# A pre-norm attention and feed-forward kernel: lead-in reordered by tile and over two queues, feed-forward weight quantised in other places, output weight loaded later

### Which function is being tuned?

```python
# x: (4, 512, 512) float32; 16 heads of 32; fp8 blocks of 128
x = x + attn(layernorm(x), w_qkv, w_out, q_gamma, k_gamma)
x = x + ffn(layernorm(x), weight)

def attn(x, w_qkv, w_out, q_gamma, k_gamma):
    q, k, v = split(x @ w_qkv)                      # each (4, 16, 512, 32)
    q, k = rmsnorm(q, q_gamma), rmsnorm(k, k_gamma)
    q, k = q * cos + rotate_half(q) * sin, k * cos + rotate_half(k) * sin
    s = where(causal, q @ k.T / sqrt(32), -1e30)
    return (softmax(s) @ v) @ w_out

def ffn(x, weight):                                 # both quantised to fp8 e4m3 and back
    return quant_dequant(x) @ quant_dequant(weight).T
```

### What was edited?

- The input of the first batch is loaded in four tiles, each with its own semaphore; the first part of w_qkv is loaded from ScalarE's queue, and the second and third have a semaphore each. GpSimd clears k_stack before the layer norm's power instead of after it.
- The first projection starts by tile and by block; the third part of w_qkv is split between the copies of that projection. Two tiles of step 2's projection move ahead of step 0.
- The 24 stack copies of step 0 are issued twelve on SyncE's queue and twelve on ScalarE's.
- The four tiles of the feed-forward weight are quantised: two in the lead-in, one in step 0, one in step 2 (before: three and one), and are transposed in steps 0, 0, 1 and 3.
- The output weight is loaded into xh in step 2 and split in step 3 (before: into x1 in step 0, split in steps 1 and 2).

The diff, cut to its core (helpers `stack_rows` and `load_w_qkv` are new):

```diff
@@ -54,6 +54,8 @@
...
 H_AT = ((), (), (0, 1), (2, 3), ())
+WFFN_AT = {(0, 0): 0, (0, 1): 1, (1, 0): 2, (3, 0): 3}
+WFFN_BANK = (3, 2, 3, 3)
@@ -244,8 +248,8 @@
         wq_stage = [prob[:, 3 * i:3 * i + 3, :].rearrange("p a n -> p (a n)") for i in range(3)]
-        wq_stage.append(x1[:, 0:3, :].rearrange("p a n -> p (a n)"))
-        wffn_stage = [x1[:, 3, :], prob[:, 9, :], att[:], v[:, 3].rearrange("p t n -> p (t n)")]
+        wq_stage.append(v[:, 1:4].rearrange("p g t n -> p (g t n)"))
+        wffn_stage = [x1[:, t, :] for t in range(3)] + [q8[:].rearrange("p a n -> p (a n)").bitcast(F32)]
@@ -314,6 +318,21 @@
...
+        def stack_rows(eng, s, hg, rows, src, ready):
+
+            eng.wait_ge(ready, 2 * (s + 1))
+            for r, i in rows:
+                for j in range(HG):
+                    eng.dma_start(f((q_stack, k_stack)[i][r * HD:(r + 1) * HD, hg % 2, j, :]),
+                                  f(src[j * HD:(j + 1) * HD, i, :])).then_inc(s_stack, 16)
+
+        def load_w_qkv(eng, part, done):
+
+            lo, hi = W_PARTS[part]
+            for i in range(G):
+                eng.dma_start(of_groups(wq_stage[i], lo, hi),
+                              of_groups(w_qkv[i * P:(i + 1) * P, :], lo, hi)).then_inc(done[i], 16)
@@ -339,28 +352,29 @@
...
-            q.dma_start(xh[:], x_t[0]).then_inc(s_x, 16)
-            for lo, hi, done in ((0, 1, s_wload), (1, G, [s_wrest] * G)):
-
-                for i in range(G):
-                    q.dma_start(of_groups(wq_stage[i], lo, hi), of_groups(w_qkv[i * P:(i + 1) * P, :], lo, hi)).then_inc(done[i], 16)
+            for t in range(TT):
+                q.dma_start(xh[:, t, :], x_t[0][:, t, :]).then_inc(s_x0[t], 16)
+            load_w_qkv(q, 1, [s_wpart1] * G)
...
             q.dma_start(gamma[:, 1, :], k_gamma.rearrange("(o n) -> o n", o=1).to_broadcast([P, HD])).then_inc(s_tload, 16)
+            load_w_qkv(q, 2, [s_wpart2] * G)
+            q.wait_ge(s_qT, 2)
...
                 q.dma_start(wffn_stage[t], w_ffn[t * P:(t + 1) * P, :]).then_inc(s_wffn_ld, 16)
-            stack(0, 0)
+            stack_rows(q, 0, 0, ((0, 0), (1, 0)), qkT_hi, s_qk_hi)
+            stack_rows(q, 0, 0, ((2, 0),), qkT_lo, s_qk_lo)
...
                     s = 4 * b + hg
+                    if first and hg == 2:
+                        q.wait_ge(s_hT, TT * 2)
+                        q.dma_start(xh[:], w_out.rearrange("(g p) n -> p g n", p=P)).then_inc(s_wout_ld, 16)
...
                         stack(s + 1, (hg + 1) % G)
-                    if first and hg == 0:
-                        q.wait_ge(s_wq_T, G)
-                        q.dma_start(x1[:], w_out.rearrange("(g p) n -> p g n", p=P)).then_inc(s_wout_ld, 16)
                     if first and hg == 3:
-                        q.wait_ge(s_wout_lo, 1)
+                        q.wait_ge(s_wq_T, 3)
@@ -392,12 +406,13 @@
                 s = 4 * b + hg
-                if hg == 1 and first:
-                    pe.wait_ge(s_wffn_lo, G)
                 if first and hg == 0:
-                    pe.wait_ge(s_wffn_lo, 2)
...
                     return
+                if first:
+                    pe.wait_ge(s_wffn_lo, min(s + 1, 3))
+                if s == G:
+                    pe.wait_ge(s_wffn_lo, G)
@@ -548,10 +565,8 @@
...
                 pe.wait_ge(s_wq, (QC + 1) * (t + 1))
-                if t < 2:
-                    pe.wait_ge(s_raw, TT * 2)
                 for g in range(G):
-                    mm = pe.transpose(slot[t][:, g * P:(g + 1) * P], wffn_stage[t][:, g * P:(g + 1) * P], ident[:])
+                    mm = pe.transpose(slot[WFFN_BANK[t]][:, g * P:(g + 1) * P], wffn_stage[t][:, g * P:(g + 1) * P], ident[:])
@@ -565,9 +580,9 @@
...
                         transpose_h(b + 1, t)
-                if first and hg == 0 and k in (2, 3):
+                if first and (hg, k) in WFFN_AT:
                     banks_free(s)
-                    transpose_wffn(k)
+                    transpose_wffn(WFFN_AT[hg, k])
@@ -691,15 +706,15 @@
...
-                    delay = G if first and hg == 0 else 0
-                    for c in range(G * TT + delay):
-                        if more2 and c < G * TT:
+                    early = G * 2 if first and hg == 0 else 0
+                    for c in range(G * TT):
+                        if more2 and c >= early:
                             project(s + 2, (hg + 2) % G, c // G, [c % G])
-                        if c == G + delay and more1:
+                        if c == G and more1:
                             transpose_qk(s + 1)
-                        if c - delay in SCORES_AT:
-                            scores(s, hg, SCORES_AT.index(c - delay))
-                        if c == MAX_AT + delay:
+                        if c in SCORES_AT:
+                            scores(s, hg, SCORES_AT.index(c))
+                        if c == MAX_AT:
@@ -716,17 +731,23 @@
...
                 transpose_h(0, t)
-            pe.wait_ge(s_wlo, G)
-            pe.wait_ge(s_hT_lo, TT)
             for t in range(TT):
-                project(0, 0, t)
+                pe.wait_ge(s_hT_lo, t + 1)
+                if t == 0:
+                    for i in range(G):
+                        pe.wait_ge(s_wlo, i + 1)
+                        project(0, 0, t, [i])
+                else:
+                    project(0, 0, t)
...
             transpose_qk(0)
+            pe.wait_ge(s_raw, TT * 2)
+            pe.wait_ge(s_wlo, G * len(W_PARTS))
             for t in range(2):
-                transpose_wffn(t)
+                project(2, 2, t)
@@ -868,6 +889,8 @@
...
                         act.wait_ge(s_hT, TT * (b + 1))
+                        if b == 1:
+                            act.wait_ge(s_wout_lo, G)
@@ -881,6 +904,10 @@
...
                             copy_qkv(s + 2, (hg + 2) % G, t)
+                            if first and hg == 3:
+                                act.wait_ge(s_wout_ld, 16)
+                                for g in (2 * t - 2, 2 * t - 1):
+                                    act.copy(wout_hi[:, g], xh[:, g]).then_inc(s_wout_hi, 1)
@@ -902,9 +929,6 @@
...
                         ln_apply(b + 1)
-                    if first and hg == 1:
-                        act.wait_ge(s_wout_ld, 16)
-                        act.copy(wout_hi[:], x1[:]).then_inc(s_wout_hi, 1)
@@ -913,24 +937,32 @@
...
+            load_w_qkv(act, 0, s_wload)
...
                 h_hi(0, i)
-            act.wait_ge(s_wrest, 16 * G)
-            for part in (1, 2):
-                for i in range(G):
-                    split_hi(*W_PARTS[part], i)
-            for t in range(TT):
+            act.wait_ge(s_wpart1, 16 * G)
+            for i in range(G):
+                split_hi(*W_PARTS[1], i)
+            for t in range(2):
                 copy_qkv(0, 0, t)
+            act.wait_ge(s_wpart2, 16 * G)
+            for i in range(2):
+                split_hi(*W_PARTS[2], i)
+            copy_qkv(0, 0, 2)
+            for i in range(2, G):
+                split_hi(*W_PARTS[2], i)
+            copy_qkv(0, 0, 3)
             square(0)
+            act.wait_ge(s_wlo, G * len(W_PARTS))
...
                 copy_qkv(1, 1, t)
+            square(1)
             qk_hi(0)
-            square(1)
-            for t in range(2):
-                wffn_split_hi(t)
+            stack_rows(act, 0, 0, ((2, 1), (0, 1)), qkT_hi, s_qk_hi)
+            stack_rows(act, 0, 0, ((1, 1),), qkT_lo, s_qk_lo)
@@ -938,8 +970,11 @@
...
             def ln_stats(b):
-                dve.wait_ge(s_x, 16 * (b + 1))
                 for t in range(TT):
+                    if b == 0:
+                        dve.wait_ge(s_x0[t], 16)
+                    elif t == 0:
+                        dve.wait_ge(s_x, 16 * b)
@@ -1070,8 +1105,7 @@
             def wffn_quant(t):
-                if t == 0:
-                    dve.wait_ge(s_wffn_ld, 16 * TT)
+                dve.wait_ge(s_wffn_ld, 16 * TT)
@@ -1116,12 +1150,17 @@
...
                             normalise(s - 1, k)
-                    if first and hg == 0:
-                        wffn_quant(3)
-                        for t in (2, 3):
+                    if first:
+                        for t in [t for (h, _), t in WFFN_AT.items() if h == hg]:
...
                         ln_shift(b + 1)
+                    if first and hg in (0, 2):
+                        wffn_quant(2 + hg // 2)
+                    if first and hg == 3:
+                        for g in range(G):
+                            dve.wait_ge(s_wout_hi, g + 1)
+                            dve.tensor_tensor(wout_lo[:, g], xh[:, g], f(wout_hi[:, g]), ALU.subtract).then_inc(s_wout_lo, 1)
@@ -1145,26 +1181,28 @@
...
             for i in range(2):
-                dve.memset(q8[:, i, 0:2], 0.0).then_inc(s_qT, 1)
+                dve.memset(mag[:, i:i + 1], 0.0).then_inc(s_qT, 1)
+            def split_lo(part, rows=range(G)):
+                lo, hi = W_PARTS[part]
+                for i in rows:
```

(49 more changed lines are left out.)

### What does the profiler show before the change?

How to read it: one execution, slowest core, us unless ns; L and a number is a source line. 1 busy time by engine, 2 the same in 40 slices (tenths; PEclk the granted TensorE clock), 3 DMA queues, 4 the chain that set the end, 5 groups by cost and what they waited for, 6 DMA issues and landing times.

```text
span 555.0 us, 8955 instructions
## 1 busy us (share of the span) xinstructions
PE 473.1 (85%) x3202; PEld 348.9 (63%) x3202; DVE 395.6 (71%) x1023; ACT 224.8 (41%) x481; POOL 272.2 (49%) x189
## 2 busy tenths in 40 slices
PE   1685677999998999898998999999999886989465
PEld 1684646685866776767585867575867653557344
DVE  5989496766659476889786677878746878665542
ACT  3422145555353525453534444444351351404441
POOL 3067046457392837293918292757555393101340
PEclk9997778999999999999999999999999996999769
DMA  8205142413264031312372221314330313320001
GB/s 297 93 2 154 40 98 89 98 43 92 62 185 118 20 87 29 73 45 68 106 227 57 53 63 39 77 34 122 138 92 1 82 34 77 113 77 2 2 19 57
DMA packets 30252, 43.88 MB, mean 79 GB/s; under 512 B 7296, under 2 KB 10752, under 8 KB 30208
## 3 DMA queue, kind: packets, MB, share of 16 engines
q1 hardware_dynamic: 28112, 40.04, 26.9%
q10 hardware_dynamic: 2096, 3.28, 1.7%
HBM read 13.80 MB, written 4.19 MB: 32 GB/s over the span
## 4 chain that ended last, share of the span: by engine, by line
PE 65%; DVE 22%; ACT 5%; DMA 3%; SPq 2%; issue 2%; POOL 0%; DVEq 0%; ACTq 0%
DVE sp L992 7%; PE gp L436 6%; PE sp L464 6%; PE gp L437 6%; PE gp L438 6%; PE pv L508 6%; PE dn L508 5%; PE tp L488 5%; PE tp L483 4%; SPq L333 2%; PE tp L449 2%; ACT prob L771 2%; DVE qkT_lo L981 2%; DVE ln_st L943 2%; PE gp L382 2%
## 5 line engine op out<-in xcount | busy, mean ns | idle before, releaser
L992 DVE CUSTOM_DVE_ANT_0 sp<-sp,mask_q 128x128 f32<-128x128 f32 (+3 forms) x256 | 121.4, 513 | 55.9 <-PE sp L464 54.0
L771 ACT ACTIVATE prob<-tp 128x512 f32<-128x512 f32 x150 | 82.4, 601 | 75.5 <-PE tp L488 72.5
L436 PE MATMUL gp<-wqkv_hi,hT_hi 128*128 128x384 f32 x256 | 93.0, 363 | 11.5 <-DVE wffn_lo L1090 6.3
L464 PE MATMUL sp<-k_stack,q_stack 96*128 96x128 f32 (+3 forms) x256 | 76.8, 356 | 14.1 <-DVE rowmax L992 8.9
L437 PE MATMUL gp<-wqkv_lo,hT_hi 128*128 128x384 f32 x256 | 88.8, 347 | 0.0
L438 PE MATMUL gp<-wqkv_hi,hT_lo 128*128 128x384 f32 x256 | 88.3, 345 | 0.0
L1289 POOL TENSOR_TENSOR ss<-ss,half_neg 128x32 f32<-128x32 f32 x16 | 87.4, 5463 | 0.6 <-DVE ss L969 0.5
L1299 POOL TENSOR_TENSOR rot<-qk,rope_c 128x512 f32<-128x512 f32 x32 | 40.4, 1282 | 80.6 <-ACT qk L751 79.3
L488 PE MATMUL tp<-q_stack,k_stack 97*128 97x384 f32 (+2 forms) x240 | 69.7, 374 | 0.0
L751 ACT COPY qk<-gp 128x256 f32<-128x256 f32 x64 | 23.9, 374 | 106.3 <-PE gp L438 101.3
L436 PEld LDWEIGHTS gp<-wqkv_hi,hT_hi 128*128 128x128 f32 x256 | 50.4, 197 | 23.7 <-issue 17.4
(11 more groups left out here) (228 smaller groups left out, 858.4 us busy)
## 6 DMA issues: line engine op xcount, KB each, us to landing
q_stack<-qkT_hi SPq DMA_DIRECT2D x128, 64.0 KB, 2.0
k_stack<-qkT_hi SPq DMA_DIRECT2D x128, 64.0 KB, 2.0
q_stack<-qkT_lo SPq DMA_DIRECT2D x64, 64.0 KB, 2.0
k_stack<-qkT_lo SPq DMA_DIRECT2D x64, 64.0 KB, 2.0
x<-in_L_attn_x SPq DMA_DIRECT2D x4, 1024.0 KB, 5.5
out<-x SPq DMA_DIRECT2D x16, 256.0 KB, 2.1
xh<-in_L_attn_x ACTq DMA_DIRECT2D x3, 1024.0 KB, 6.4
prob<-in_L_attn_w_qkv SPq DMA_DIRECT2D x3, 576.0 KB, 7.1
```

The source lines that it names most:

```text
L436: pe.matmul(dst, a_hi[:, i, :], w_hi[:, i], start=(i == 0), stop=False)
L464: mm = pe.matmul(bank[:, lo:lo + width], q_st[:, j, t * P:(t + 1) * P], k_st[:, j, 0:width], start=(i == 0), stop=True, skip_group_check=True)
L771: act.activation(prob[:, v, :], tp[v % 2][:], ACT.Exp, scale=SM_SCALE).then_inc(s_exp, 1)
L992: ins = dve.tensor_tensor_reduce(out=src, in0=src, in1=mask_q[:, N - w:N], scale=1.0, scalar=NEG, op0=ALU.add, op1=ALU.max, accum_out=m[:, ...
```

### How long did it take before?

| | before |
|---|---|
| time, median of 3 runs (lowest, highest) | 557.92 us (557.68, 558.88) |
| profiled execution, its own time | 556.78 us |
| its span | 555.0 us |
| TensorE matmul busy | 473.1 us (85%) |
| VectorE busy | 395.6 us (71%) |
| ScalarE busy | 224.8 us (41%) |
| GpSimd busy | 272.2 us (49%) |
| chain of waits, shares of the span | TensorE 65%, VectorE 22%, ScalarE 5%, DMA 3%, SyncE's issuing 2% |

### Did it help?

The edit saved 2.4% of the run time.

The changed kernel takes 543.82 us (median of 4 runs, 542.37 to 546.96) against 558.21 us (4 runs, 557.68 to 558.88): a ratio of 0.9755, 95% interval [0.9721, 0.9788]. The profiled execution took 542.48 us with a span of 540.7 us, 14.3 us less than the span before.

The account below looks back on a forecast made before the run. The prediction took a single chain of waits in the first 90 us, from layer norm to first scores, as the bound. Its terms, 7.5 - 1 + 7 + 3 - 0.5, gave 16 to 17 us, so 541 us, range 536.5 to 545.5 us.

Parts of the forecast that it names:

- two queues issue side by side and save 7 us: Stack copies of step 0: 24 issues on one queue take 15 us, two queues of twelve about 7.6 us; saves 7 us.
- the first matrix product would start near 12.5 us: Lead-in: input tiles normalised near 11 us, first product near 12.5 us instead of 20.47 us; saves 7 to 8 us.
- needs only one tile: First projection: its first product needs only one input tile and one block, so it starts near 12.5 us.
- the term of 7.5 us: Lead-in gain entered in the sum for the earlier first matrix product, given as 7 to 8 us.
- the square put ahead of the transposed copy: First projection: one square now stands ahead of the transposed copy and costs about 1 us back.
- step 0 gains 3 us: Step 0: the 2.9 us wait for the quantised last feed-forward tile goes, two projection tiles precede the scores; 3 us.
- the moved quantisation costs 0.5 us: Tiles quantised in steps 0 and 2, output weight split in step 3: VectorE time mostly under GpSimd's power; 0.5 us back.
- The wait of 6.3 us for the weight's low part: Step 0: wait for the feed-forward weight's low part lies under the stack copies and brings nothing of its own.
- The other side: Slower, chance 0.03: copy queues share one path, quantisation in steps 0 and 2 delays the next transposes 5 us each; 561 us.

### Why was the prediction nearly right?

The forecast was 541 us with 536.5 to 545.5 us; the kernel took 543.8 us, 14.4 us less than the 558.2 us of before.

The main cause: the 24 small copies that bring queries and keys of step 0 to their partitions were issued one after the other on one queue, 15 us long, and the first scores waited for the last of them; on two queues they take 8.0 us. With all copies on one queue again the changed kernel took 549.85 us instead of 543.82 us, and its first row maximum came 6.5 us later. The second cause: GpSimd cleared k_stack for 3.67 us while VectorE normalised the first input, and VectorE stood still beside it. With the clearing put back there, its four instructions took 5.47 us instead of 1.92 us, the first projection was done 4.4 us later as counted from the statistics, and the kernel took 549.59 us. With both put back it took 554.14 us, so they hold 10 of the 14.4 us.

The two queues give their full worth only with one tile less quantised ahead of step 0. With the two queues alone in the kernel before, VectorE was busy with the third tile until the first row maximum at 56.67 us, and 5.2 us were gained there; in the changed kernel it has that tile behind the first row maxima of step 0, and they begin at 50.49 us. Quantising a tile takes VectorE about 6 us there, so this move is a condition of the gain. What it is worth with all else kept was not tried.

- That two queues issue side by side and save 7 us: right. The scores started 7.3 us earlier for it, of which 6.5 us reached the row maxima, because VectorE was still quantising a weight tile. Scores were forecast at 47 us and began at 48.4 us.
- That the first matrix product would start near 12.5 us, a gain of 7 to 8 us: this step failed. It started at 16.35 us, 4.1 us earlier than before. The prediction took the input's tiles to be normalised near 11 us (they were at 14.4 us), from a load that before was there at 5.8 us; cut into four loads, and with weights loaded on a second queue beside it, its last tile came at 9.7 us, and the statistics ended 2.1 us later than before (10.4 against 8.3 us). With the weights behind the input on one queue it came at 6.7 us, with one load for the whole input at 6.5 us. The other part of the miss is in "needs only one tile": the program has the statistics of all four tiles ahead of the one power that scales them, and TensorE transposes all four tiles (from 13.17 us on) before the first product. So 5.9 us pass between the end of the statistics and the first product, and with the input there at 6.5 us the product still started at 15.0 us, with its last tile there at 6.7 us at 13.5 us.
- The sum hardly suffered, and that was luck, because of something the prediction left out: TensorE went from the transposes into the projection without a pause, and ran it at full clock from the start (0.34 us a product), where before it idled first and ran the first tile at half clock (0.52 us a product). The last copy of the first projection came 6.05 us earlier (25.11 against 31.16 us), so the term of 7.5 us measured 6 us. That the missing pause alone does this is not shown: in the profile of the changed kernel with all copies on one queue there was none either, and the first five products still ran at half clock.
- That the square put ahead of the transposed copy costs 1 us: right. The stack copies began 5.0 us earlier (38.94 against 43.91 us), 1.1 us less than the 6.05 us.
- That step 0 gains 3 us and the moved quantisation costs 0.5 us, as it lies under GpSimd's power: the size was nearly right, its reason only half. Steps 0 and 1 together became 2.1 us shorter (54.58 to 52.52 us between first row maxima). Step 0 alone lost 3.9 us, but the quantisation does lie on the path: the chain of waits of the changed kernel runs through VectorE without a gap from 62.7 us to 77.8 us, 6.1 us of it the quantising. The scores of step 1 had started at 73.7 us, and VectorE took their first row maximum only at 76.6 us. TensorE, left waiting for 2.1 us, then went on in step 1 at a granted clock of 0.68 (76.7 to 82.0 us; before, 90.8 to 96.0 us, 1.00), and step 1 took 1.9 us longer. The projection tiles moved ahead of step 0 brought nothing that shows: from the first row maximum of step 0 to the statistics of the next input were 11.8 us before and 12.1 us after.
- Another 1.1 us were given back between steps 2 and 15, 0.6 us of it in step 3 (22.8 to 23.4 us), where the split of the output weight and one weight tile's transposes now stand. That these two are the reason was not tried alone.
- The wait of 6.3 us for the weight's low part brought nothing of its own, as forecast, while one queue issued all copies. With two queues alone in the kernel before, it came forward a little: the scores began at 55.2 us, 1.8 us after the last copy was there (at about 53.4 us), and the kernel took 551.8 us.
- The other side, slower by a shared path of the queues, was not met.
- The forecast had the whole 16 to 17 us won by the time the steps run evenly. There, at the first row maximum of step 15, the profiles are 12.3 us apart, and 2.0 of the 14.3 us between them come behind it, from nothing that was changed. Without these the time would have been near 545.8 us, just outside the range: that the number fits is in part luck.
- The steps settle to about 23 us only in the first batch (22.8 us in steps 2 and 3); later ones take about 29 us. Nothing in the sum rests on this.

What stays open is about 2 us of the profiled difference: it arises after the first row maximum of step 15, in code that did not change, with a granted clock of 0.83 against 0.77 in the last 40 us. Six further profiles of related kernels took between 68.0 and 71.7 us for that stretch. The shortest, with 68.0 us, had a granted clock of 1.00 in its first 28 us and of 0.83 in the last 40 us; the longest, with 71.3 to 71.7 us, had 0.94 and 0.79. What sets it there was not tried.

### What carries over to other kernels?

Where many small copies gate a stage, count the issues on each queue: their issuing (0.63 us each here), not their bytes, set the time, and a second queue halved it; then look at what else now ends last. Keep GpSimd's fills away from the instructions of VectorE that stand on the path. On the first load, look at when the last piece lands: four loads beside a second busy queue brought it later (7.8 to 9.7 us) than four loads with one queue (6.7 us) or one load beside a second queue (6.5 us). A gain there still has to pass every later stage, and here none of it showed in the medians. Read a forecast step against the order of the program: a product that needs one tile still waits if its engine has four tiles to transpose first.

### What was not expected of the hardware?

- The same four input loads, in four kernels with the same load code, let the last statistics start at 9.73, 8.72, 7.77 and 8.48 us: up to 2 us from one execution to another.
- An earlier input can be worth little: with the weights behind the input on one queue the first product came 2.9 us earlier, TensorE was busy 4.09 of 6 us between 25 and 31 us, its clock then fell to 0.79, the stack copies began 0.9 us earlier, and the kernel took 545.0 us against 543.8 us, the same within the intervals.
- Loading a quarter of the input first did not bring the whole sooner: four loads of 256 KB needed 2.15 us to issue and their last tile landed at 7.8 to 9.7 us, one of 1 MB needed 0.45 us and landed at 6.5 us, with the second queue at work in both.
